# Graph attention: three heads of a block in one PSUM bank, and a flat-edge mask of its own for the last head in odd groups

## The diff under test

A block's heads 0 to 2 now lie side by side in a PSUM bank of their own (396 of 512 columns), and its head 3 in one of two shared banks, three blocks to a bank. The adjacency matmuls of heads 0 to 2 are one of 198 columns, and that of head 3 is one of 66. In odd groups of the stages 1 to 9 (`split`), VectorE makes a further mask for head 3, the ANDed mask XOR the adjacency, in a ring of four (`flat`). There the steep mask of head 3 meets only the 66 steep columns, and the flat mask takes the place of the adjacency in the 66-column matmul. ScalarE copies banks one by one, and three blocks' head 3 at a time. VectorE takes 4 of the 8 compares in ten groups of a stage of six blocks, and 3 in the others (before: 4 in nineteen). The last stage is finished in parts of three blocks and one (before: two and two).

```diff
-    def head_place(nb, j, h):
-        if nb == 4 or j < 2:
-            return 2 * j + h // 2, h % 2 * VA
-        if h < 2:
-            return 2 + j, h * VA
-        return 2 * (j - 2) + h - 2, 2 * VA
+    SIDE = 3
+    def head_place(j, h):
+        if h < SIDE:
+            return j, h * VA
+        return MB + j // SIDE, j % SIDE * VA
...
+    FREED = MB + 2
+    RZ = 4
+    def split(c, g):
+        return 0 < c < LAST and g % 2 == 1
...
-        return 4 if g < 6 or g % 2 else 3
+        return 4 if g in (0, 2, 4, 7, 13, 17, 22, 24, 28, 30) else 3
...
+            def copy_sums(c, js):
+                for j in range(js.start, js.stop):
+                    wait_block(c, j)
+                    nc.scalar.activation(stage[:, j, 0:SIDE * VA], psum[:, j, 0:SIDE * VA], ACT.Copy).then_inc(
+                        bank_free, 1)
+                n = js.stop - js.start
+                nc.scalar.activation(
+                    stage[:, js, SIDE * VA:H * VA],
+                    psum[:, MB + js.start // SIDE, 0:n * VA].rearrange("p (j w) -> p j w", j=n),
+                    ACT.Copy).then_inc(bank_free, 1)
...
+            def xor_adj(i):
+                if not split(i // NG, i % NG):
+                    return
+                z = splits_before(i)
+                u = i // UNIT
+                dve.wait_ge(masks_ready, i + 1)
+                nc.vector.tensor_tensor(flat16[:, z % RZ],
+                                        masks16[:, i % RING, H - 1].rearrange("p t m -> p (t m)"),
+                                        adj16[:, u % AU, i % UNIT].rearrange("p t m -> p (t m)"),
+                                        ALU.bitwise_xor).then_inc(flat_ready, 1)
...
                     compare(c, g)
+                    xor_adj(NG * c + g - 2)
                     and_adj(NG * c + g - 1)
                     finish_step(c - 1, g)
...
                 for h in range(H):
-                    bank, o = head_place(nb, j, h)
-                    nc.tensor.matmul(psum[:, bank, o:o + VA], masks[:, i % RING, h, t, js], vals_am[:, n, h],
+                    bank, o = head_place(j, h)
+                    w = VQ if h == SIDE and split(c, g) else VA
+                    nc.tensor.matmul(psum[:, bank, o:o + w], masks[:, i % RING, h, t, js], vals_am[:, n, h, 0:w],
                                      start=n == 0 and o == 0, stop=False, skip_group_check=True)
                 a8 = adj8[:, i // UNIT % AU, i % UNIT, t, js]
-                for a in range(2):
-                    bank, o = head_place(nb, j, 2 * a)
...
+                o = psum[:, j, 0:SIDE * VA].rearrange("p (h w) -> p h w", h=SIDE)[:, :, VQ:VA]
+                nc.tensor.matmul(o, a8, vals_a[:, n, 0:SIDE], start=False, stop=n == NT - 1, skip_group_check=True)
+                bank, o = head_place(j, SIDE)
+                edges = flat[:, splits_before(i) % RZ, t, js] if split(c, g) else a8
+                last = nc.tensor.matmul(psum[:, bank, o + VQ:o + VA], edges, vals_a[:, n, SIDE], start=False,
+                                        stop=n == NT - 1, skip_group_check=True)
...
                     pe.wait_ge(masks_ready, NG * c + g + 1)
+                    if split(c, g):
+                        pe.wait_ge(flat_ready, splits_before(NG * c + g) + 1)
...
                         if c and g == 0:
-                            pe.wait_ge(block_free, MB * (c - 1) + last_beside(BLOCKS[c - 1], nb, j) + 1)
+                            side = j // SIDE
+                            pe.wait_ge(bank_free, FREED * (c - 1) + min((SIDE + 1) * (side + 1), FREED))
...
                 pe.wait_ge(masks_ready, NG * (c + 1))
+                if c:
+                    pe.wait_ge(flat_ready, splits_before(NG * (c + 1)))
```

More of the change, by code:

```diff
@@ L53, in gat_kernel, with sides, splits_before @@
     first_scores = nc.dram_tensor("first_dst_scores_dram", (H * MB, P), F32, kind="Internal").ap()
-    def head_place(nb, j, h):
-        if nb == 4 or j < 2:
-            return 2 * j + h // 2, h % 2 * VA
-        if h < 2:
-            return 2 + j, h * VA
-        return 2 * (j - 2) + h - 2, 2 * VA
[L64 to L69, removed]
+    SIDE = 3
[3 more added lines that the diff above has]
+        return MB + j // SIDE, j % SIDE * VA
+    def sides(c):
+        return [slice(j, min(j + SIDE, BLOCKS[c])) for j in range(0, BLOCKS[c], SIDE)]
+    FREED = MB + 2
+    RZ = 4
+    def split(c, g):
+        return 0 < c < LAST and g % 2 == 1
+    def splits_before(i):
+        return sum(split(k // NG, k % NG) for k in range(i))
     def dve_share(c, g):
@@ L102, in gat_kernel @@
         masks16 = masks_raw[:].bitcast(U16).rearrange("p (r h t m) -> p r h t m", r=RING, h=H, t=G)
+        flat_raw = sb("flat", [P, RZ * G * MC // 4], F32)
+        flat = flat_raw[:].bitcast(FP8).rearrange("p (r t m) -> p r t m", r=RZ, t=G)
+        flat16 = flat_raw[:].bitcast(U16).rearrange("p (r x) -> p r x", r=RZ)
         adj8 = sb("adj8", [P, AU, UNIT, G, MC], FP8)
@@ L196, in gat_kernel @@
         masks_ready = sem("masks_ready")
+        flat_ready = sem("flat_ready")
         block_done = sem("block_done")
-        block_free = sem("block_free")
+        bank_free = sem("bank_free")
         halves_added = sem("halves_added")
@@ L286, in _ @@
                         load_x(c + 2)
-            for s in range(2):
-                js = slice(2 * s, 2 * s + 2)
+            for s, js in enumerate(sides(LAST)):
                 sp.wait_ge(out_ready, NCH + s)
-                sp.dma_start(out_b[:, MB * LAST + 2 * s:MB * LAST + 2 * s + 2], x_res[:, LAST % 2, js]).then_inc(
-                    out_stored, 16)
+                sp.dma_start(out_b[:, MB * LAST + js.start:MB * LAST + js.stop],
+                             x_res[:, LAST % 2, js]).then_inc(out_stored, 16)
             sp.wait_ge(out_stored, 16 * (NCH + 1))
@@ L324, in _ @@
                     inverse_std(u // UPC - 1, slice(0, MB))
-            for s in range(2):
-                inverse_std(LAST + s, slice(2 * s, 2 * s + 2))
+            for s, js in enumerate(sides(LAST)):
+                inverse_std(LAST + s, js)
         @block.scalar
@@ L362, in compare, with wait_block @@
                 last.then_inc(act_masks, 1)
[L364 to L370, removed]
+            stage = stage_raw.rearrange("p (j w) -> p j w", j=MB)
+            def wait_block(c, j):
+                if j < BLOCKS[c] - 1:
+                    act.wait_ge(block_done, (MB - 1) * c + j + 1)
                 else:
                     act.wait_ge(slot_free, NG * (c + 1))
[L373 to L381, removed]
+            def copy_sums(c, js):
[8 more added lines that the diff above has]
+                    ACT.Copy).then_inc(bank_free, 1)
             for b in range(NXB):
@@ L408, in _ @@
                             act.wait_ge(y_ready, c - 1)
-                        for j in range(BLOCKS[c - 1]):
-                            copy_block(c - 1, j)
+                        for js in sides(c - 1):
+                            copy_sums(c - 1, js)
                     compare(c, g)
             act.wait_ge(y_ready, LAST)
-            for j in range(BLOCKS[LAST]):
-                copy_block(LAST, j)
+            for js in sides(LAST):
+                copy_sums(LAST, js)
         @block.vector
@@ L609, in finish_step @@
                 if g == 6:
-                    dve.wait_ge(block_free, MB * (c + 1))
+                    dve.wait_ge(bank_free, FREED * (c + 1))
                     add_halves(js).then_inc(halves_added, 1)
@@ L668, in _ @@
             link(add_bias(k, slice(0, BLOCKS[LAST])))
-            for s in range(2):
-                js = slice(2 * s, 2 * s + 2)
-                dve.wait_ge(block_free, MB * LAST + 2 * s + 2)
+            for s, js in enumerate(sides(LAST)):
+                dve.wait_ge(bank_free, FREED * LAST + js.stop + s + 1)
                 link(add_halves(js))
@@ L733, in block_tile @@
                 n = g * G + t
-                nb = BLOCKS[c]
                 js = slice(j * P, (j + 1) * P)
                 for h in range(H):
-                    bank, o = head_place(nb, j, h)
-                    nc.tensor.matmul(psum[:, bank, o:o + VA], masks[:, i % RING, h, t, js], vals_am[:, n, h],
+                    bank, o = head_place(j, h)
+                    w = VQ if h == SIDE and split(c, g) else VA
+                    nc.tensor.matmul(psum[:, bank, o:o + w], masks[:, i % RING, h, t, js], vals_am[:, n, h, 0:w],
                                      start=n == 0 and o == 0, stop=False, skip_group_check=True)
                 a8 = adj8[:, i // UNIT % AU, i % UNIT, t, js]
-                for a in range(2):
-                    bank, o = head_place(nb, j, 2 * a)
[L744 to L752, removed]
+                o = psum[:, j, 0:SIDE * VA].rearrange("p (h w) -> p h w", h=SIDE)[:, :, VQ:VA]
[4 more added lines that the diff above has]
+                                        stop=n == NT - 1, skip_group_check=True)
                 return last
```

## What the kernel has to compute

```python
h_prime = (x @ weight.T).reshape(n, heads, f_out)          # n = 8192, heads = 4, f_out = 32
alpha_src = sum(h_prime * att_src, axis=-1)
alpha_dst = sum(h_prime * att_dst, axis=-1)
C = alpha_src[None, :, :] + alpha_dst[:, None, :]          # target, source, head
adj_t = adj_matrix.T[..., None]                            # 0 or 1
tau = adj_t * exp(maximum(0.2 * C, C))
att_weights = tau / sum(tau, axis=1, keepdims=True)
z = einsum('mnh,nhf->mhf', adj_t * att_weights, h_prime)
out = layernorm(x + z.reshape(n, heads * f_out) + bias)
```

## Baseline

| what | before |
|---|---|
| median of three runs | 1533.02 us (1531.14 to 1533.71) |
| the profiled execution | 1534.3 us, its span 1532.5 us |
| TensorE (PE) busy | 1481.3 us, 97% |
| VectorE (DVE) busy | 1410.8 us, 92% |
| ScalarE (ACT) busy | 1348.9 us, 88% |
| GpSimd (POOL) busy | 192.5 us, 13% |
| chain that ended last | PE 81%, ACT 11%, DVE 5% |

### Profiler output for the unedited kernel

The page is one execution under the profiler, slowest core; times in us unless marked ns, Lnnn a source line. Parts: engine busy times, 40 slices in busy tenths (PEclk is TensorE's granted clock), DMA queues, the critical chain, the costliest instruction groups (busy, mean ns, idle before and its releaser), DMA issues.

```text
span 1532.5 us, 58997 instructions
## 1 busy us (share of the span) xinstructions
PE 1481.3 (97%) x27276; PEld 1477.3 (96%) x27276; DVE 1410.8 (92%) x1972; ACT 1348.9 (88%) x1704; POOL 192.5 (13%) x209
## 2 busy tenths in 40 slices
PE   5799989999999999999999999999999999999997
PEld 5799989999999999999999999999999999999997
DVE  3999999979998998999899989989998998998798
ACT  3799999889988998989898899889989998988894
POOL 1000000200111011111011100210111020111120
PEclk9899999999999999999999999999999999999999
DMA  8455776676487658538866764866585577656643
GB/s 199 44 43 45 97 91 45 58 101 52 34 87 84 53 46 111 46 33 84 92 47 51 108 51 36 85 85 54 44 110 49 44 75 80 45 44 60 43 29 40
DMA packets 117532, 100.60 MB, mean 66 GB/s; under 512 B 3852, under 2 KB 111012, under 8 KB 117156
## 3 DMA queue, kind: packets, MB, share of 16 engines
q0 software_dynamic: 92928, 67.12, 56.8%
q1 hardware_dynamic: 24356, 29.70, 6.4%
HBM read 293.80 MB, written 4.34 MB: 195 GB/s over the span
## 4 chain that ended last, share of the span: by engine, by line
PE 81%; ACT 11%; DVE 5%; issue 2%; DMA 1%; SPq 0%; POOLq 0%; DVEq 0%; POOL 0%; ACTq 0%
PE psum L739 53%; PE psum L745 17%; ACT masks_raw L360 10%; PE psum L751 10%; DVE masks_raw L438 2%; DVE fin L507 1%; ACT vals_am L348 1%; DMA drow<-first_dst_scores_dram 1%; PE psum L709 0%; ACT vals_a L348 0%; DVE masks_raw L546 0%; DMA vals_am<-in_xT_dram 0%; ACT vals_am L338 0%; DVE bn L591 0%; DVE fin L601 0%
## 5 line engine op out<-in xcount | busy, mean ns | idle before, releaser
L739 PE MATMUL psum<-vals_am,masks_raw 128*128 128x132 f16 x16384 | 1457.9, 220 | 29.4 <-DVE masks_raw L546 24.0
L360 ACT ACTIVATE masks_raw<-drow,s_steep 128x768 fp8e4<-128x768 f32 (+1 forms) x1558 | 1281.9, 908 | 102.0 <-PE psum L751 100.6
L739 PEld LDWEIGHTS psum<-vals_am,masks_raw 128*128 128x128 fp8e4 x16384 | 1049.5, 97 | 31.5 <-issue 16.5
L745 PE MATMUL psum<-vals_a,adj 128*128 128x132 f16 x5632 | 989.4, 220 | 0.0
L438 DVE TENSOR_SCALAR masks_raw<-drow,s_neg 128x768 fp8e4<-128x768 f32 (+1 forms) x1258 | 696.8, 611 | 90.0 <-PE psum L751 86.5
L546 DVE TENSOR_TENSOR masks_raw<-masks_raw,adj 128x3072 uint16<-128x3072 uint16 (+1 forms) x352 | 597.5, 1698 | 4.6 <-issue 4.6
L751 PE MATMUL psum<-vals_a,adj 128*128 128x66 f16 x5120 | 579.1, 194 | 0.0
L745 PEld LDWEIGHTS psum<-vals_a,adj 128*128 128x128 fp8e4 x5632 | 492.2, 98 | 0.3 <-issue 0.3
L751 PEld LDWEIGHTS psum<-vals_a,adj 128*128 128x128 fp8e4 x5120 | 396.8, 97 | 0.0
L309 POOL DMA_DIRECT2D adj<-in_adj_dram x176 | 162.9, 927 | 1126.0 <-PE psum L751 1079.2
L375 ACT ACTIVATE fin<-psum 128x528 f32<-128x528 f32 x24 | 14.5, 608 | 27.9 <-PE psum L751 14.9
(11 more groups left out here) (57 smaller groups left out, 133.3 us busy)
## 6 DMA issues: line engine op xcount, KB each, us to landing
adj<-in_adj_dram POOLq DMA_DIRECT2D x160, 384.0 KB, 7.7
drow<-dst_scores_dram SPq DMA_DIRECT2D x9, 1536.0 KB, 11.0
vals_am<-in_xT_dram SPq DMA_DIRECT2D x8, 512.0 KB, 5.1
adj<-in_adj_dram POOLq DMA_DIRECT2D x16, 256.0 KB, 5.8
fin<-in_x_dram SPq DMA_DIRECT2D x10, 384.0 KB, 7.9
out_dram<-fin SPq DMA_DIRECT2D x10, 384.0 KB, 2.6
drow<-first_dst_scores_dram SPq DMA_DIRECT2D x1, 1536.0 KB, 7.7
drow<-dst_scores_dram SPq DMA_DIRECT2D x1, 1024.0 KB, 8.2
```

Source lines behind the costliest of these rows:

```text
L360: last = nc.scalar.activation(masks[:, i % RING, h, t, 0:P * BLOCKS[c]], d[:, h], ACT.Sigmoid, scale=STEEP, bias=s_steep[:, n, h:h + 1], s ...
L739: nc.tensor.matmul(psum[:, bank, o:o + VA], masks[:, i % RING, h, t, js], vals_am[:, n, h], start=n == 0 and o == 0, stop=False, skip_grou ...
L745: last = nc.tensor.matmul(psum[:, bank, o:o + 2 * VA].rearrange("p (h w) -> p h w", h=2)[:, :, VQ:VA], a8, vals_a[:, n, 2 * a:2 * a + 2], ...
```

## Measured

Faster: a run takes 3.6% less time than it did.

The changed kernel takes 1478.76 us (median of four runs, 1476.78 to 1480.40) beside 1533.37 us for the kernel before: a ratio of 0.9644, 95% interval 0.9632 to 0.9656.

A forecast was written before the change was run, and what follows sets the result against it. TensorE was taken to bound nine stages: 136.1 us less 5.7 for columns gives 130.4, raised to some 132.7 for jitter between three close engines. So 9 x 3.4 = 30 us less, 1503 us, range 1484 to 1526.

The forecast's parts named there:

- the surcharge: Nine stages of six blocks: jitter between three engines near 130 us makes a stage some 132.7 us, not TensorE's 130.4.
- the three looked tied: Per stage of the nine: TensorE needs 130.4 us, ScalarE 129.9, VectorE 129.3, none with slack.
- the price of a compare: ScalarE, nine stages: 9 more compares a stage, nine taking 7.66 us, so 7.7 us more occupied time.
- the other term: TensorE in the nine stages: by columns alone 4.2% goes, 5.7 us a stage, leaving 130.4 us.
- The first and last stages: Stages of four and of the first six blocks keep their columns; they and the tail are taken as unchanged.
- The way to the other side: ScalarE keeps 9 us of release and copying delays: 139 us a stage, kernel about 1557 us; chance of slower 0.10.

## Review

### Why the prediction was wrong in size

The change took 54.6 us off the kernel (1533.4 to 1478.8); the forecast was 30 us less, 1503, and its range ended at 1484.

**The main cause.** TensorE sets the pace of the nine stages of six blocks, before and after, and a tile of its work became shorter: on average 354.6 ns from start to start before, 337.2 after, 384 tiles a stage. A stage went from 136.12 to 129.49 us, which is 384 x 337.2 ns = 129.5 us of TensorE and nothing else; TensorE idled 0.2 us in 1097 us. Of the 6.6 us, 5.2 come from the 66 columns that half of the tiles lose: with the split, and the places in PSUM as before, a stage without waits of TensorE took 130.96 us. 1.45 come from six matmuls a tile in place of seven in two blocks of three: with the new places in PSUM, and no split, a stage took 134.66 us.

**The step that failed** was the surcharge: "three engines need about 130 us each, none with slack ... I expect some 132.7 us a stage". It puts 2.3 us on top of the longest engine, TensorE's 130.4 us, for jitter between the three; that is 9 x 2.3 = 21 us, and the forecast missed by 24. The runs showed no such cost: TensorE's idle time was 0.2 us in 1097. When the mask matmul of head 3 was cut to 66 columns in every group, so that TensorE no longer held the others, the mask makers took 128.25 us a stage: they were inside TensorE's 129.5 us, and the ring of six groups passed the whole of TensorE's shorter time on.

**Why the three looked tied.** ScalarE was put at 129.9 us a stage; in the changed kernel it idles 1.9 us of 129.4, so 127.5. VectorE was put at 129.3 and needed about 128 (12.9 us of idle time in some 8.5 stages). For ScalarE the price of a compare is the small part: it was taken as 0.85 us from nine in 7.66 us, but a stretch of n is n - 1 spacings and one whole duration. The long stretch of the changed kernel shows the spacing: 145 compares in 120.08 us, less one duration of 0.923, are 0.827 us each. For nine compares that is 0.2 us. With head 3 narrow everywhere all 150 took 124.04 us without a pause, which leaves 3.5 us of the 127.5 for the copies. The larger part lies in the waits of before: idle time was not all that they took, for each of them also ended an overlap, some 0.1 us, which came back when the wait went. The kernel before had 137 listed waits of ScalarE for TensorE in 8.06 stages, 17 a stage, so some 1.6 us of the 2.4 (an estimate); the rest was not taken apart. The waits of the kernel before, 303 to 1400 us (us in total, times, longest):

```profile
ACT masks_raw L360 <- PE psum L751: 87.8, 105, 1.5
...
ACT fin L375 <- PE psum L751: 13.0, 16, 0.9
ACT fin L377 <- PE psum L751: 8.0, 16, 0.8
```

The timeline of ScalarE in the changed kernel, one stage:

```profile
467.46 120.08 ACT L372 ACTIVATE masks_raw<-drow,s_steep 128x768 fp8e4<-128x768 f32 x145
588.01 4.24 ACT L372 ACTIVATE masks_raw<-drow,s_steep 128x768 fp8e4<-128x768 f32 x5 [0.47 <-PE psum L770]
592.15 1.25 ACT L388 ACTIVATE fin<-psum 128x396 f32<-128x396 f32 x3
...
594.75 0.50 ACT L388 ACTIVATE fin<-psum 128x396 f32<-128x396 f32 x1 [0.57 <-PE psum L770]
596.11 0.50 ACT L388 ACTIVATE fin<-psum 128x396 f32<-128x396 f32 x1 [0.85 <-PE psum L770]
```

One unbroken stretch takes 120 of the stage's 129.4 us, where the kernel before had a wait of 0.8 us after every four to nine compares; the waits that are left are 0.47, 0.57 and 0.85 us. The Trainium skill, in "ScalarE: Activation LUTs" under "What ACT_TABLE_LOAD costs", has back-to-back activations overlap by about 93 ns; the trace agrees (0.923 - 0.827 = 0.096 us).

**The smaller error, in the other term.** TensorE's own need was put at 130.4 us, from columns at 0.45 ns each. Time does not go with columns alone: in the kernel before, a tile of 792 columns took 350.8 ns in six matmuls and 356.5 in seven. By columns the whole gain would have been the split's, 5.7 us; it is 5.2 for the split (66 columns fewer in the same six matmuls are 27.1 ns, 0.41 ns a column) and 1.45 for the matmuls. That is 0.9 us a stage, 8 us in nine. The two errors make 29 us; about 2 us were lost outside these stages, and the medians lie 3 us less apart than the profiled spans that the stages are read from, which leaves the 24. The Trainium skill, in "TensorE: Matmul & The Clock Gate" under "Wait — 56ns, not 53.3ns?", gives back-to-back matmuls the time of their columns at 2.4 GHz and a fixed cost of about 2.5 ns each. At a granted clock of 1.00, which is that level, 792 columns are 330 ns by this rule, an estimate, and the rows here leave 3.5 ns a matmul on average in a tile of six, and 3.8 in one of seven; that is about 1 ns more, and the rows decide.

**What held.** TensorE bounds, and masks come close behind. The moved compares are a needed part: with the compares shared between VectorE and ScalarE as before, the changed kernel took 1502.5 us, 23.8 more, with VectorE's idle time before compares at 2.0 us in 1097 and TensorE waiting for it once a stage. So the 16 XORs are hidden only because VectorE gave nine compares to ScalarE, which had the time. The first and last stages were taken as unchanged: 0.7 us is lost up to the start of stage 1, nothing is gained in the last stage, and the tail loses 1.1 us.

**What did not come.** The way to the other side was that 9 of ScalarE's 13.6 us of idle time a stage are delays that a shorter TensorE leaves in place, 1557 us (its 129.9 + 9 is 2.8 us more than 136.1, not 2.6). 1.9 us were left: nearly all of the idle time had been waiting for room in the ring.

### What to carry to other kernels

Where one engine is busy throughout and the others wait for it through a ring of some depth, add up what each engine needs by itself, and take the longest; a surcharge for closeness needs a row that shows it. This was seen in one kernel, with a ring of six groups. Take the price of an instruction from spacings in a long stretch, not from a duration or from a short stretch that ends with one, and count instructions beside columns. When work moves from the bounding engine to a second one, move as much from the second to a third: here the change gave 30.5 us without that, and 54.6 with it.

### What the runs showed of the hardware that was not expected

A wait of TensorE can cost more than its own length, when the granted clock is lower after it. In the kernel with head 3 narrow in every group TensorE waits once a stage. One of these waits is 3.10 us long, up to 712.17 us, and a later one 3.07 us, up to 839.99 us. The windows view has the time after the earlier wait in its first line and the time around the later one in the others (stretch, length, busy of PE, PEld, DVE, ACT, POOL, granted clock, then two numbers of the DMA):

```profile
712.20:715.20 3.00, 3.00 (x56) 3.00 (x57) 3.00 (x4) 3.00 (x5) 0.00 (x0) 1.00 1.04 159
...
826.00:836.00 10.00, 10.00 (x189) 10.00 (x187) 10.00 (x16) 10.00 (x13) 0.74 (x1) 1.00 0.94 111
836.00:841.00 5.00, 1.93 (x32) 1.77 (x30) 5.00 (x7) 5.00 (x7) 0.74 (x1) 0.94 0.82 275
841.00:844.00 3.00, 3.00 (x35) 2.94 (x33) 3.00 (x6) 3.00 (x4) 0.00 (x0) 0.54 1.05 124
844.00:848.00 4.00, 4.00 (x78) 4.00 (x75) 4.00 (x6) 3.05 (x7) 0.00 (x0) 1.00 0.44 42
```

From 841 us the granted clock is 0.54 on average for 3 us, near the lower of the two levels (1.2 of 2.4 GHz), and 1.00 again after that: 35 matmuls start in these 3 us, and 78 in the next 4. After the earlier wait, no shorter, it stays at 1.00. Of the stages 2 to 8 of this kernel, the two without a low clock took 127.3 and 127.4 us, the five with one 128.6 to 129.4. In the changed kernel with the compares shared as before, the clock is low after a shorter wait, 1.92 us up to 860.65 us:

```profile
860.00:863.00 3.00, 2.35 (x26) 2.34 (x27) 3.00 (x5) 2.19 (x3) 0.34 (x1) 0.67 1.06 225
863.00:866.00 3.00, 3.00 (x44) 2.97 (x42) 3.00 (x5) 1.00 (x2) 0.00 (x0) 0.76 1.10 129
866.00:870.00 4.00, 4.00 (x75) 4.00 (x73) 4.00 (x6) 1.89 (x4) 0.00 (x0) 1.00 0.32 31
```

Over the first 6 us some 6 x (1 - 0.715) = 1.7 us of full clock are missing, nearly as much as the wait itself; wait and clock together are the 3.6 us by which this stage (133.1 us) lies above the 129.5 us of the changed kernel. There VectorE hardly idled, so part of this may be time in which it had to be waited for anyway. Where TensorE itself set the pace, the low clock did lengthen the stage. With the split, and the places in PSUM as before, TensorE stopped for 1.98 us up to 465.13 us and for 1.67 us up to 863.73 us, and then:

```profile
465.00:469.00 4.00, 3.87 (x48) 3.87 (x48) 1.75 (x3) 0.56 (x1) 0.30 (x1) 0.57 0.33 32
...
863.80:868.00 4.20, 4.20 (x84) 4.20 (x84) 3.38 (x5) 2.48 (x4) 0.00 (x0) 1.00 1.04 72
```

After the first, 4 x (1 - 0.57) = 1.7 us of full clock are missing, VectorE and ScalarE mostly wait, and the stage is 4.0 us longer than a quiet one: twice the wait. After the second the clock stays at 1.00, and the stage is 1.9 us longer. What decides whether the clock falls after a wait is not shown here. In the changed kernel the clock is 1.00 in the 100 us from 800 us, and TensorE has no such wait.
